# A new order of the key, score and context steps in the small-head attention of a four-layer block

## The chip, the cores and the metric

The kernel runs on one core of one Trainium2 chip. The metric is the device time of one execution in microseconds (us), the median of several. Engines are named TensorE (PE; PEld are its weight loads), VectorE (DVE), ScalarE (ACT), GpSimd (POOL) and SyncE (SP).

## The reference

Two sequences of 512 tokens, 512 wide, pass through four parts, each with a layer norm ahead and a residual added: attention with dequantized 4-bit weights (32 heads of 128), a mixture of eight low-rank experts, attention with 32 small heads, and the experts again. The change touches the third part alone:

```python
# D_MODEL 512, N_HEADS 32, N_KV_HEADS 8, D_HEAD 16, GROUP 4, B 2, T 512
qg = q.reshape(B, N_KV_HEADS, GROUP, T, D_HEAD)
att = jnp.einsum('bhgqd,bhkd->bhgqk', qg, k) / math.sqrt(D_HEAD)
att = jnp.where(causal[None, None, None], att, -jnp.inf)
probs = jax.nn.softmax(att, axis=-1)
ctx = jnp.einsum('bhgqk,bhkd->bhgqd', probs, v)
out = ctx.reshape(B, N_HEADS, T, D_HEAD).transpose(0, 2, 1, 3).reshape(B, T, D_MODEL)
return out @ Wo
```

## The kernel before, in words

Every engine has its own program, written out in the order in which the engine works it off; they wait for each other on counting semaphores. The small-head attention works on 16 sets (SETS): set q is one of the eight key heads with its four query heads, for one of the two sequences. For each set there are the following pieces of work.

- Score steps `b_scores(q, c, i)`: TensorE multiplies queries by keys in query rows (L1308) and adds the causal mask by matmuls with `sel` (L1293), for the pair c of query heads (c is 0 or 1; the two heads of a pair lie on two halves of 64 rows). i is the tile of queries: i = 3 is 512 keys wide, i = 1 256, and i = 2 does tiles 2 and 0 together. The step exists only for the row maxima: `b_max` on VectorE reduces it (L1911 and L1912 for i = 2, L1914 for i = 3 and 1). The steps take turns on two pairs of banks of the accumulation memory, in the order of the list `B_STEPS`; a step waits until VectorE has read the step two places before it.
- The turn of the maxima `b_turn_max(q)`: once all six score steps of a set are reduced, GpSimd splits the maxima into three bf16 terms in five small operations (`b_split`, L662 to L670), TensorE turns them (L1320), and VectorE copies them out (`b_max_out`, L1921). It has a place in `B_STEPS` as well.
- Key steps `b_keys(q, step)`, step 0 to 4: TensorE computes the scores again, now with keys on the rows (L1327), subtracts the turned maxima by a matmul (L1332) and adds the mask (L1293). A step fills two of three banks; `b_exps` on ScalarE turns each bank into exponentials in `pt` (L743, L747), ten loads for a set. A key step waits until the exponentials of the loads up to two before its first one are done.
- The product with V, `b_pv(q, kt)`, kt 0 to 3 (L1384), float32, in four column strips of 32 in one bank. kt = 0 waits for all ten exponentials of the set, and for VectorE's work on the context before it in the same bank. After kt = 3, `b_ctx_out` on ScalarE copies the context out (L753), `b_ctx_turn` on TensorE turns it (L1394), and `b_ctx` on VectorE divides by the sums (L1896, L1898).

The work is staged over sets: in iteration q of the loop, TensorE does the key steps of set q, the score steps (1, 2) and (1, 1) and the turn of the maxima of set q + 1, the score steps (0, 2), (0, 3), (0, 1) and (1, 3) of set q + 2, the product with V of set q - 1, and turns the context of set q - 2. All of this is an order written out by hand, one for each engine. The score steps of VectorE are in the order of `B_STEPS`, as `bs_ps` and `bs_read` count them.

```python
                at = STEP_AT[q, c, i]
                if at >= 2:
                    pe.wait_ge(bs_read, at - 1)
```

is the wait of a score step, and

```python
                load = LOADS * q + 2 * step
                heads = range(2)
                out_at = [key_bank(load + f) for f in heads]
                if load >= 2:
                    pe.wait_ge(bexp, load - 1)
```

that of a key step.

Of the kernel before, what the change touches and what calls it, by code (L numbers as in the profile page):

```python
# [28 lines left out]
ST = S // P  # L29
# [76 lines left out]
SETS = 2 * KV_HEADS  # L106
B_STEPS = [(0, 0, 3), (0, 0, 2), (0, 0, 1), (0, 1, 3)]
for _q in range(SETS):
    B_STEPS += [(_q, 1, 2)]
    B_STEPS += [(_q + 1, 0, 2), (_q + 1, 0, 3)] if _q + 1 < SETS else []  # L110
    B_STEPS += [(_q, 1, 1)]
    B_STEPS += [(_q + 1, 0, 1), (_q + 1, 1, 3)] if _q + 1 < SETS else []
    B_STEPS += [(_q, "max", 0)]
STEP_AT = {step: i for i, step in enumerate(B_STEPS)}
KEY_BANKS = (4, 6, 7)

# [4 lines left out]
LOADS = 10  # L121
# [49 lines left out]
def build(nc, t_in, out):  # L171
    ctx = ExitStack()
    with ctx:
# [155 lines left out]
        def key_bank(load):  # L329

            return bank[KEY_BANKS[load % 3]]
# [348 lines left out]
        def _(act):  # L680
# [53 lines left out]
            def b_exps(q, which):  # L734


                home = GROUP * (q % 2)
                for i in which:
                    act.wait_ge(bk_ps, LOADS * q + i + 1)
                    ps = key_bank(LOADS * q + i)  # L740
                    if i < 8:
                        f, part, c = i % 2, i // 2 % 2, i // 4
                        act.activation(pt[:, home + 2 * c + f, part * S:(part + 1) * S], ps, ACT.Exp,  # L743
                                       scale=c_score_b[:, 0:1]).then_inc(bexp, 1)
                    else:
                        f = i - 8
                        act.activation(pt[:, home + f:home + f + 3:2, 2 * S:TRI], ps.rearrange("p (c n) -> p c n", c=2),  # L747
                                       ACT.Exp, scale=c_score_b[:, 0:1]).then_inc(bexp, 1)
# [217 lines left out]

            for q in range(SETS + 2):
                if q < SETS:
                    b_exps(q, range(LOADS - 1))
                if 1 <= q <= SETS:  # L970
                    b_ctx_out(q - 1)
                if q < SETS:
                    b_exps(q, range(LOADS - 1, LOADS))
            for t in range(NT):
                m_high(NT + t, 1.0)
            experts(1)
# [3 lines left out]
        def _(pe):  # L980
# [316 lines left out]
            def b_scores(q, c, i):  # L1297


                j, b = q // 2, q % 2  # L1300
# [3 lines that stand above are left out]
                tiles = ((2, P), (0, 0)) if i == 2 else ((i, 0),)  # L1304
                for ti, o in tiles:
                    for f in range(2):
                        rows = slice(f * P // 2, (f + 1) * P // 2)
                        pe.matmul(bank[2 * (at % 2) + f][:, o:o + (ti + 1) * P],  # L1308
                                  qt_b[rows, 2 * j + c, b * S + ti * P:b * S + (ti + 1) * P],
                                  kt_b[rows, j, b * S:b * S + (ti + 1) * P], start=True, stop=False)  # L1310
                    mm = b_mask(0, [bank[2 * (at % 2) + f][:, o + ti * P:o + (ti + 1) * P] for f in range(2)])
                mm.then_inc(bs_ps, 1)

            def b_turn_max(q):

                at = STEP_AT[q, "max", 0]
                pe.wait_ge(bs_read, at - 1)
                pe.wait_ge(bsplit_done, q + 1)
                for i in range(ST):
                    mm = pe.matmul(bank[2 * (at % 2)][:, i * P:(i + 1) * P], m_stack[:, i], ident_b[:], start=True,  # L1320
                                   stop=True)
                mm.then_inc(bs_ps, 1)
# [11 lines left out]
            def b_keys(q, step):  # L1334
# [10 lines that stand above are left out]
                if step == 4:  # L1345
                    pieces = ((0, 2, 0), (1, 2, 2 * P))
                else:
                    c = step // 2
                    pieces = ((c, 1, 0), (c, 3, 3 * P)) if step % 2 else ((c, 0, 0),)
                for c, kt, o in pieces:  # L1350
                    for f in heads:
                        key_scores(q, c, f, kt, out_at[f][:, o:o + S - kt * P])
                    if step == 0:
                        pe.wait_ge(bs_read, STEP_AT[q, "max", 0] + 1)
                    for f in heads:
                        less_max(q, c, f, kt, out_at[f][:, o:o + S - kt * P])
                    mm = b_mask(1, [out_at[f][:, o:o + P] for f in heads])
                mm.then_inc(bk_ps, 2)
# [14 lines left out]
            def b_pv(quad, kt):  # L1373


                j, b = quad // 2, quad % 2
                if kt == 0:
                    if quad:
                        pe.wait_ge(bctx, quad)
                    pe.wait_ge(bexp, LOADS * (quad + 1))  # L1380
                w = S - kt * P
                for hh in range(GROUP):
                    rows = slice(hh * P // GROUP, (hh + 1) * P // GROUP)
                    mm = pe.matmul(bank[CTX_BANK][rows, kt * P:S], bv[:, b * ST + kt, j * B_VD:j * B_VD + P // GROUP],  # L1384
                                   pt[:, GROUP * b + hh, T_OFF[kt]:T_OFF[kt] + w], start=(kt == 0),
                                   stop=(kt == ST - 1))
                if kt == ST - 1:
                    mm.then_inc(bctxt_ps, 1)
# [8 lines left out]
            for q in range(-1, SETS + 2):  # L1397
                here = 0 <= q < SETS
                ahead = q + 1 < SETS
                ahead2 = q + 2 < SETS  # L1400
                back = 1 <= q <= SETS
                if ahead:
                    b_scores(q + 1, 1, 2)
                if here:
                    b_keys(q, 0)
                if q >= 2:
                    b_ctx_turn(q - 2)
                if ahead2:
                    b_scores(q + 2, 0, 2)
                    b_scores(q + 2, 0, 3)  # L1410
                if here:
                    b_keys(q, 1)
                if back:
                    b_pv(q - 1, 0)
                if here:
                    b_keys(q, 2)
                if ahead:
                    b_scores(q + 1, 1, 1)
                if back:
                    b_pv(q - 1, 1)  # L1420
                if here:
                    b_keys(q, 3)
                if ahead2:
                    b_scores(q + 2, 0, 1)
                    b_scores(q + 2, 1, 3)
                if back:
                    b_pv(q - 1, 2)
                if here:
                    b_keys(q, 4)
                if ahead:  # L1430
                    b_turn_max(q + 1)
                if back:
                    b_pv(q - 1, 3)

            turn(NT, ctx_b[:, 0], bctx, 2 * KV_HEADS - 1)
            for t in range(NT):
# [10 lines left out]
        def _(dve):  # L1447
# [455 lines left out]
            def b_max(q, c, i):  # L1903

                at = STEP_AT[q, c, i]
                two = banks[:, 2 * (at % 2):2 * (at % 2) + 2]
                dve.wait_ge(bs_ps, at + 1)
                if i == 2 and c == 0 and q >= 2:
                    dve.wait_ge(bsplit_done, q - 1)
                if i == 2:  # L1910
                    dve.tensor_reduce(smax_b[:, q % 2, c, :, 2], two[:, :, P:4 * P], AX, ALU.max)  # L1911
                    last = dve.tensor_reduce(smax_b[:, q % 2, c, :, 0], two[:, :, 0:P], AX, ALU.max)  # L1912
                else:
                    last = dve.tensor_reduce(smax_b[:, q % 2, c, :, i], two[:, :, 0:(i + 1) * P], AX, ALU.max)  # L1914
                last.then_inc(bs_read, 1)
# [10 lines left out]
            for q in range(-1, SETS + 2):  # L1926
                ahead = q + 1 < SETS
                ahead2 = q + 2 < SETS
                if ahead:
                    b_max(q + 1, 1, 2)  # L1930
                if q >= 2:
                    b_ctx(q - 2)
                if ahead2:
                    b_max(q + 2, 0, 2)
                    b_max(q + 2, 0, 3)
                if ahead:
                    b_max(q + 1, 1, 1)
                if ahead2:
                    b_max(q + 2, 0, 1)
                    b_max(q + 2, 1, 3)  # L1940
                if ahead:
                    b_max_out(q + 1)
            m_low(NT, 1.0)
            y_adds(NT, 1.0, c_out_b, 3)
            experts(1, None)
# [82 lines left out]
```

## Time and profile before

| | |
|---|---|
| time, median of 3 runs | 1054.89 us (1051.13 to 1055.22) |
| the profiled execution | 1051.13 us, span 1049.3 us |
| TensorE busy | 972.3 us, 93% |
| VectorE busy | 793.0 us, 76% |
| ScalarE busy | 622.8 us, 59% |
| GpSimd busy | 578.9 us, 55% |
| small-head attention, first score step to last context | 813.3 to 970.5 us |

The span is the time from the first to the last instruction that the profiler recorded; the execution's own time is 1.8 us longer. Shares of busy time are means over the whole program. Matmuls are pipelined and their ends are modelled, so the start of the next block of matmuls is the better mark of how long one took.

### The profile page before, as it was taken

What the parts mean: (1) busy time and instruction counts of PE and PEld (TensorE: products, weight loads), DVE (VectorE), ACT (ScalarE), POOL (GpSimd) and SP (SyncE); (2) the same over time, 40 slices, a digit from 0 to 9 for tenths busy, and PEclk for the clock granted to TensorE, in tenths of its full rate; (3) what the DMA queues carried; (4) which work ended last, traced back from release to release, by engine and by line L of the source; (5) the groups of instructions that cost most, each with busy time, mean ns of one, the idle gap of its engine ahead of it and who ended that gap; (6) DMA issues with size and microseconds to landing.
All of it is one profiled execution on the core that took longest, in us unless ns stands there. A gap on an engine that the chain in (4) does not pass through costs nothing.

```text
span 1049.3 us, 21660 instructions
## 1 busy us (share of the span) xinstructions
PE 972.3 (93%) x7971; PEld 546.7 (52%) x7971; DVE 793.0 (76%) x1613; ACT 622.8 (59%) x1362; POOL 578.9 (55%) x569
## 2 busy tenths in 40 slices
PE   3588999999999999999999999878988699998998
PEld 1255555555555555555555555435555355554554
DVE  5977787887886887877887888766877788883744
ACT  2267766666666666675665764634457488887231
POOL 3877876876876876867867765132755011110111
PEclk9999999999999999999999999989999699999999
DMA  7174364375374384464484463410000000000002
GB/s 282 52 196 134 73 196 132 76 196 129 78 196 128 61 213 115 78 191 117 84 196 113 93 157 103 123 26 1 1 2 1 1 3 3 2 2 2 1 2 81
DMA packets 179897, 95.52 MB, mean 91 GB/s; under 512 B 168032, under 2 KB 168544, under 8 KB 175200
## 3 DMA queue, kind: packets, MB, share of 16 engines
q1 hardware_dynamic: 170016, 49.64, 21.8%
q10 hardware_dynamic: 9792, 44.59, 12.7%
q8 instruction: 69, 1.13, 0.4%
q14 instruction: 20, 0.16, 0.0%
HBM read 50.17 MB, written 2.10 MB: 50 GB/s over the span
## 4 chain that ended last, share of the span: by engine, by line
PE 78%; DVE 8%; POOL 5%; issue 4%; ACT 4%; DMA 1%; SPq 0%; ACTq 0%; POOLq 0%; DVEq 0%
PE bank L983 15%; PE bank L985 15%; PE bank L984 15%; PE bank L1384 4%; PE bank L1070 3%; PE bank L1071 3%; PE bank L1072 3%; PE bank L1091 3%; PE bank L1092 3%; PE bank L1093 3%; PE bank L1327 2%; PE bank L1308 2%; PE bank L1332 2%; PE bank L1293 1%; PE bank L1073 1%
## 5 line engine op out<-in xcount | busy, mean ns | idle before, releaser
L498 POOL TENSOR_TENSOR rt<-rt 128x512 f32<-128x512 f32 x80 | 101.0, 1266 | 148.6 <-DVE rt L1567 148.6
L1597 DVE SCALAR_TENSOR_TENSOR bw_hi<-bank,rden,bw_hi 128x128 f16<-128x128 f32 (+3 forms) x256 | 123.3, 545 | 60.4 <-ACT bw_hi L762 60.4
L731 ACT ACTIVATE bank<-bank,shift,c_score 128x128 f32<-128x128 f32 (+3 forms) x256 | 147.2, 604 | 2.1
L762 ACT ACTIVATE bw_hi<-bank,rden 128x128 f16<-128x128 f32 (+3 forms) x256 | 114.0, 529 | 30.5 <-DVE rden L1590 30.5
L1581 DVE TENSOR_REDUCE smax<-bank 128x1 f32<-128x512 f32 (+3 forms) x256 | 109.4, 483 | 26.3 <-PE bank L1073 24.9
L726 ACT ACTIVATE shift<-smax,c_score 128x4 f32<-128x4 f32 x64 | 19.0, 297 | 154.0 <-DVE smax L1581 154.0
L983 PE MATMUL bank<-xt,wq_hi 128*128 128x512 f16 x256 | 97.6, 381 | 2.5 <-DVE rt L1567 2.3
L743 ACT ACTIVATE pt<-bank,c_score_b 128x512 f32<-128x512 f32 x128 | 81.0, 686 | 28.6 <-PE bank L1293 28.6
L983 PE MATMUL bank<-wo_hi,arena 128*128 128x512 f16 x256 | 97.3, 380 | 0.4 <-DVE x L1609 0.4
L984 PE MATMUL bank<-xt,wq_hi 128*128 128x512 f16 x256 | 97.5, 381 | 0.0
L985 PE MATMUL bank<-xt,wq_lo 128*128 128x512 f16 x256 | 97.3, 380 | 0.0
L984 PE MATMUL bank<-wo_lo,arena 128*128 128x512 f16 x256 | 97.3, 380 | 0.0
L985 PE MATMUL bank<-wo_hi,arena 128*128 128x512 f16 x256 | 97.3, 380 | 0.0
L505 POOL TENSOR_TENSOR arena<-rt,arena 128x512 f16<-128x512 f32 x80 | 92.2, 1156 | 5.7 <-ACT arena L715 5.7
L1070 PE MATMUL bank<-arena 128*128 128x512 f16 (+3 forms) x256 | 77.6, 303 | 15.7 <-DVE bw_hi L1597 7.9
L1565 DVE TENSOR_TENSOR rt<-bank,sin_a 64x512 f32<-64x512 f32 x80 | 55.5, 693 | 39.1 <-PE bank L985 38.3
L1091 PE MATMUL bank<-bw_lo,arena 128*128 128x512 f16 (+3 forms) x256 | 77.2, 302 | 7.0 <-DMA bw_lo<-bw_hi 7.0
L1071 PE MATMUL bank<-arena 128*128 128x512 f16 (+3 forms) x256 | 77.7, 304 | 0.0
L1072 PE MATMUL bank<-arena 128*128 128x512 f16 (+3 forms) x256 | 77.7, 304 | 0.0
L1092 PE MATMUL bank<-bw_lo,arena 128*128 128x512 f16 (+3 forms) x256 | 77.3, 302 | 0.0
L1093 PE MATMUL bank<-bw_lo,arena 128*128 128x512 f16 (+3 forms) x256 | 74.0, 302 | 0.0
L1914 DVE TENSOR_REDUCE smax_b<-bank 128x2 f32<-128x1024 f32 (+1 forms) x64 | 58.8, 954 | 16.4 <-PE bank L1293 16.3
(234 smaller groups left out, 2656.8 us busy)
## 6 DMA issues: line engine op xcount, KB each, us to landing
qcode<-in_q_codes ACTq DMA_DIRECT2D x8, 1024.0 KB, 5.0
qscale<-in_q_scales ACTq DMA_DIRECT2D x8, 1024.0 KB, 7.5
ocode<-in_o_codes ACTq DMA_DIRECT2D x7, 1024.0 KB, 5.0
oscale<-in_o_scales ACTq DMA_DIRECT2D x7, 1024.0 KB, 8.5
kvcode<-in_k_codes ACTq DMA_DIRECT2D x8, 256.0 KB, 7.6
kvcode<-in_v_codes ACTq DMA_DIRECT2D x8, 256.0 KB, 7.9
kvscale<-in_k_scales ACTq DMA_DIRECT2D x8, 256.0 KB, 8.2
kvscale<-in_v_scales ACTq DMA_DIRECT2D x8, 256.0 KB, 8.9
```

The lines of the kernel that those rows point to most:

```text
L731: act.activation(a_rows(i, s), a_rows(i, s), ACT.Exp, bias=shift[:, s % 2, c:c + 1], scale=c_score[:, 0:1], accum_out=bank[3][:, SUMS_AT + ...
L762: act.activation(p_row[:, s % 2, HI_AT[i]:HI_AT[i] + P_STEP * i + 1:P_STEP], turned_back(i, s), ACT.Copy, scale=rden[:, s % 2, c:c + 1]).t ...
L983: pe.matmul(out_ap, a_hi, b_hi, start=(k == 0), stop=False)
L984: pe.matmul(out_ap, a_hi, b_lo, start=False, stop=False)
L985: return pe.matmul(out_ap, a_lo, b_hi, start=False, stop=(stop and k == n - 1))
L1070: pe.matmul(o_ap, q_hi[:, s, qs], k_hi[:, b, 0:w], start=True, stop=False)
L1071: pe.matmul(o_ap, q_hi[:, s, qs], k_lo[:, b, 0:w], start=False, stop=False)
L1072: pe.matmul(o_ap, q_lo[:, s, qs], k_hi[:, b, 0:w], start=False, stop=False)
L1091: pe.matmul(o_ap, v_hi[:, b, vs], hi, start=(kt == 0), stop=False)
L1092: pe.matmul(o_ap, v_hi[:, b, vs], lo, start=False, stop=False)
L1581: dve.tensor_reduce(smax[:, s % 2, c:c + 1], bank[bk][:, o:o + (i + 1) * P], AX, ALU.max).then_inc(smax_done, 1)
L1597: dve.scalar_tensor_tensor(out=p_row[:, s % 2, LO_AT[i]:LO_AT[i] + P_STEP * i + 1:P_STEP], in0=turned_back(i, s), scalar=rden[:, s % 2, c: ...
```

## The change

The list of steps and the loops of TensorE, VectorE and ScalarE get another order; the operations stay. `B_STEPS` and TensorE's and VectorE's loops have the score steps (1, 2) and (1, 1) of set q + 1 next to each other, then (0, 3) and (0, 2) of set q + 2, the turn of the maxima, and (0, 1) and (1, 3). On TensorE kt 1, 2 and 3 of the product with V follow each other. ScalarE copies the context out ahead of its last two exponentials of a set, not its last one. VectorE's wait for the split of two sets before moves with the score step that is now first.

```diff
 for _q in range(SETS):
-    B_STEPS += [(_q, 1, 2)]
-    B_STEPS += [(_q + 1, 0, 2), (_q + 1, 0, 3)] if _q + 1 < SETS else []
-    B_STEPS += [(_q, 1, 1)]
+    B_STEPS += [(_q, 1, 2), (_q, 1, 1)]
+    B_STEPS += [(_q + 1, 0, 3), (_q + 1, 0, 2)] if _q + 1 < SETS else []
+    B_STEPS += [(_q, "max", 0)]
     B_STEPS += [(_q + 1, 0, 1), (_q + 1, 1, 3)] if _q + 1 < SETS else []
-    B_STEPS += [(_q, "max", 0)]
...
                 if q < SETS:
-                    b_exps(q, range(LOADS - 1))
+                    b_exps(q, range(8))
                 if 1 <= q <= SETS:
                     b_ctx_out(q - 1)
                 if q < SETS:
-                    b_exps(q, range(LOADS - 1, LOADS))
+                    b_exps(q, range(8, LOADS))
...
+                if here:
+                    b_keys(q, 0)
                 if ahead:
                     b_scores(q + 1, 1, 2)
                 if here:
-                    b_keys(q, 0)
+                    b_keys(q, 1)
+                if ahead:
+                    b_scores(q + 1, 1, 1)
                 if q >= 2:
                     b_ctx_turn(q - 2)
                 if ahead2:
-                    b_scores(q + 2, 0, 2)
                     b_scores(q + 2, 0, 3)
                 if here:
-                    b_keys(q, 1)
+                    b_keys(q, 2)
                 if back:
                     b_pv(q - 1, 0)
-                if here:
-                    b_keys(q, 2)
+                if ahead2:
+                    b_scores(q + 2, 0, 2)
                 if ahead:
-                    b_scores(q + 1, 1, 1)
-                if back:
-                    b_pv(q - 1, 1)
+                    b_turn_max(q + 1)
                 if here:
                     b_keys(q, 3)
                 if ahead2:
                     b_scores(q + 2, 0, 1)
-                    b_scores(q + 2, 1, 3)
                 if back:
-                    b_pv(q - 1, 2)
+                    for kt in range(1, ST):
+                        b_pv(q - 1, kt)
                 if here:
                     b_keys(q, 4)
-                if ahead:
-                    b_turn_max(q + 1)
-                if back:
-                    b_pv(q - 1, 3)
+                if ahead2:
+                    b_scores(q + 2, 1, 3)
...
-                if i == 2 and c == 0 and q >= 2:
+                if i == 3 and c == 0 and q >= 2:
                     dve.wait_ge(bsplit_done, q - 1)
...
                 if ahead:
                     b_max(q + 1, 1, 2)
+                    b_max(q + 1, 1, 1)
                 if q >= 2:
                     b_ctx(q - 2)
                 if ahead2:
+                    b_max(q + 2, 0, 3)
                     b_max(q + 2, 0, 2)
-                    b_max(q + 2, 0, 3)
                 if ahead:
-                    b_max(q + 1, 1, 1)
+                    b_max_out(q + 1)
                 if ahead2:
                     b_max(q + 2, 0, 1)
                     b_max(q + 2, 1, 3)
-                if ahead:
-                    b_max_out(q + 1)
```

## Rows read from the trace of the kernel before

**Rows 1.** Busy time in windows: PE, PEld, DVE, ACT, POOL, PEclk, DMA share, GB/s.
```profile
813.00:816.00 3.00, 1.16 (x14) 0.68 (x14) 2.04 (x3) 2.96 (x7) 0.09 (x1) 1.00 0.02 5
819.00:822.00 3.00, 2.07 (x27) 1.04 (x24) 3.00 (x5) 2.36 (x4) 0.00 (x0) 0.50 0.00 0
837.00:840.00 3.00, 2.41 (x52) 1.55 (x50) 2.96 (x4) 2.39 (x5) 0.62 (x3) 1.00 0.00 0
```

**Rows 2.** Timeline of weight loads over one iteration, first of each block: start, duration.
```profile
880.19 0.23 PEld L1320 LDWEIGHTS bank<-ident_b,m_stack 128*128 128x128 bf16 x4
880.52 0.16 PEld L1384 LDWEIGHTS bank<-pt,bv 128*32 128x32 f32 x8
880.87 0.10 PEld L1308 LDWEIGHTS bank<-kt_b,qt_b 64*128 64x128 f16 x2 [0.20 <-DVE smax_b L1914]
...
881.20 0.10 PEld L1327 LDWEIGHTS bank<-qt_b,kt_b 64*128 64x128 f16 x2
...
881.80 0.42 PEld L1394 LDWEIGHTS bank<-ident,ctx_t 128*128 128x128 f32 x4
882.39 0.10 PEld L1308 LDWEIGHTS bank<-kt_b,qt_b 64*128 64x128 f16 x2 [0.17 <-issue]
...
883.03 0.10 PEld L1327 LDWEIGHTS bank<-qt_b,kt_b 64*128 64x128 f16 x2
...
883.71 0.16 PEld L1384 LDWEIGHTS bank<-pt,bv 128*32 128x32 f32 x8
884.70 0.10 PEld L1327 LDWEIGHTS bank<-qt_b,kt_b 64*128 64x128 f16 x2 [0.84 <-ACT pt L743]
...
885.18 0.10 PEld L1308 LDWEIGHTS bank<-kt_b,qt_b 64*128 64x128 f16 x2
...
885.47 0.16 PEld L1384 LDWEIGHTS bank<-pt,bv 128*32 128x32 f32 x8
886.25 0.10 PEld L1327 LDWEIGHTS bank<-qt_b,kt_b 64*128 64x128 f16 x2 [0.62 <-ACT pt L743]
...
886.79 0.10 PEld L1308 LDWEIGHTS bank<-kt_b,qt_b 64*128 64x128 f16 x2
...
887.35 0.16 PEld L1384 LDWEIGHTS bank<-pt,bv 128*32 128x32 f32 x8
887.92 0.10 PEld L1327 LDWEIGHTS bank<-qt_b,kt_b 64*128 64x128 f16 x2 [0.41 <-ACT pt L743]
...
888.58 0.23 PEld L1320 LDWEIGHTS bank<-ident_b,m_stack 128*128 128x128 bf16 x4
```

**Rows 3.** Timeline of ScalarE in the same iteration, exponentials after K1 and K2.
```profile
883.82 1.27 ACT L743 ACTIVATE pt<-bank,c_score_b 128x512 f32<-128x512 f32 x2 [0.48 <-PE bank L1293]
885.41 1.26 ACT L743 ACTIVATE pt<-bank,c_score_b 128x512 f32<-128x512 f32 x2 [0.33 <-PE bank L1293]
```

**Rows 4.** Timeline at the end of the stage, exponentials and key steps.
```profile
948.33 0.10 PEld L1327 LDWEIGHTS bank<-qt_b,kt_b 64*128 64x128 f16 x2
```
```profile
953.93 1.27 ACT L743 ACTIVATE pt<-bank,c_score_b 128x512 f32<-128x512 f32 x2 [0.35 <-PE bank L1293]
```
```profile
954.67 0.10 PEld L1327 LDWEIGHTS bank<-qt_b,kt_b 64*128 64x128 f16 x2 [0.69 <-ACT pt L743]
```

**Rows 5.** Timeline of VectorE and GpSimd in the iteration of rows 2.
```profile
887.19 1.83 DVE L1914 TENSOR_REDUCE smax_b<-bank 128x2 f32<-128x512 f32 x2 [0.92 <-PE bank L1293]
...
887.61 0.23 POOL L670 TENSOR_TENSOR m_stack<-low_b,one 128x16 bf16<-128x16 f32 x1
```

**Rows 6.** Timeline at the start of the stage, a score step read and the next one.
```profile
820.18 0.95 DVE L1911 TENSOR_REDUCE smax_b<-bank 128x2 f32<-128x768 f32 x1
821.04 0.42 DVE L1912 TENSOR_REDUCE smax_b<-bank 128x2 f32<-128x256 f32 x1
...
821.51 0.10 PEld L1308 LDWEIGHTS bank<-kt_b,qt_b 64*128 64x128 f16 x2 [0.85 <-DVE smax_b L1912]
```

**Rows 7.** The chain that ended last, at the last set's product with V.
```profile
966.04 2.40 PE bank L1384 x32
```

## The prediction

> **What bounds the kernel now.** I read the page first: one core, TensorE 93% busy over the span. The diff touches one stage, so I cut the span into windows around it [rows 1] and then read TensorE's weight loads in order of time for one iteration [rows 2]; the reader is to see there where each block of matmuls starts. I write K0 to K4 for the key steps of a set, S12 for the score step (1, 2) and so on, T for the turn of a context, M for the turn of the maxima, P0 to P3 for the four parts of the product with V. The iteration from one M to the next takes 888.58 - 880.19 = 8.39 us, and every block starts where the one before it has gone through:
>
> M 0.33, P3 0.35, S12 0.33, K0 0.60, T 0.59, S02 with S03 0.64, K1 0.68, P0 0.99, K2 0.48, S11 0.29, P1 0.78, K3 0.54, S01 with S13 0.56, P2 0.57, K4 0.66. Sum 8.39.
>
> Two facts are hidden in these numbers. K1 and K3 are the same work, yet K1 takes 0.68 with P0 behind it and K3 0.54 with a score step behind it: going from the 64-row form of matmuls to the 128-row form costs 0.14 (K0 0.60 against K2 0.48, 0.12; I use 0.13). The four P blocks hold the cost of going back. And the rows name ScalarE as releaser ahead of K2, K3 and K4, but they don't wait for it: ScalarE's exponentials started 0.88 ahead of K2 and 0.84 ahead of K3 [rows 2, 3], while 0.74 is enough at the end of the stage, where TensorE has run out of other work (953.93 to 954.67 [rows 4]). So in steady state TensorE's own queue sets the pace, but with only 0.10 to 0.14 us to spare on the loop through ScalarE.
>
> That loop is: a key step starts, 0.71 (K2: 884.70 to 885.41) or 0.79 (K1: 883.03 to 883.82) later its first exponential starts [rows 2, 3], and 0.74 after that the next key step may start, as there are three banks and a step takes two. Two key steps in a row can't start closer than 1.45 (after K0, K2) or 1.52 (after K1, K3, K4, taking 0.78). The order before keeps them 1.55 to 1.83 apart.
>
> **The change part by part.** No instruction is added or removed, no DMA moves, and the semaphore counts stay; only the orders on TensorE, VectorE and ScalarE change. TensorE's new iteration is K0 S12 K1 S11 T S03 K2 P0 S02 M K3 S01 P1 P2 P3 K4 S13. I lay it out from the same rows, start to start (S11 and S01 0.16, that is 0.29 less a change of form; S03 and S13 0.27, that is 0.56 less 0.13 and 0.16).
>
> 1. K4 to K0. Between them only S13: 0.54 + 0.27 = 0.81. The loop asks 1.52. TensorE stands 0.71.
> 2. K0 to K1. Only S12: 0.48 + 0.33 = 0.81, the loop asks 1.45. TensorE stands 0.64.
> 3. K1 to K2. 0.54 + S11 0.16 + change of form 0.13 + T 0.59 + S03 0.27 = 1.69. Above 1.52, no wait.
> 4. K2 to K3. 0.48 + 0.13 + P0 0.99 + S02 0.33 + 0.13 + M 0.33 = 2.39. No wait on ScalarE. P0 asks that VectorE has written the context that T turned: T starts 0.16 + 0.13 after the end of K1, VectorE works 0.71 us on it, and this comes out level with P0's start, within 0.1.
> 5. K3 to K4. S01 writes the banks that S02 used, so it waits until VectorE has reduced S02. S02 starts 0.48 + 0.13 + 0.99 = 1.60 after K2; VectorE starts on a score step its own time plus 0.24 later (S01: 886.79 + 0.16, then 887.19 [rows 2, 5]), so at 2.17; the two reductions of such a step take 821.46 - 820.18 = 1.28, and TensorE starts 0.05 after [rows 6]: 3.50. The work of K3 ends at 2.39 + 0.54 = 2.93, so TensorE stands 0.57. Then S01 0.16, change 0.13, and P1, P2, P3 together: 0.78 + 0.57 + 0.35 less what lies between them. At the end of the stage all four in a row take 2.40 [rows 7], against 2.69 apart, 0.10 for each join, so 1.50 for three. K4 starts at 3.50 + 0.16 + 0.13 + 1.50 = 5.29 after K2, 2.90 after K3.
>
> The iteration: 1.52 + 1.45 + 1.69 + 2.39 + 2.90 = 9.95 us, 1.56 more than before: 1.92 us of standing, less 0.39 for three changes of form saved (11 to 8), about 0.2 for the joins, and some 0.2 that the rounding and the return from P0 leave. The orders on the other engines cost nothing by themselves: ScalarE copies the context ahead of exponentials 8 and 9, in the time in which it would wait for K4 anyhow (P3 ends as K4 begins, the copy takes 0.60, the first exponential of K4 comes 0.78 later; without that cover it would add up to 0.6 on K4 to K0). GpSimd's split of the maxima ends at 887.84, 2.66 after S11 began [rows 2, 5]; what waits for it is M, and that now comes 0.16 + 0.13 + 0.59 + 0.27 + 0.48 + 0.13 + 0.99 + 0.33 + 0.13 = 3.21 after S11, so 0.5 are left. The wait of VectorE that moves from S02 to S03 is for a split that ended an iteration ago; if not, all later reductions would queue behind it.
>
> Between K0 of set 1 and of set 14 lie 13 such iterations: 13 x 1.56 = +20.3. The edges: the first M no longer stands behind the reductions of S01 and S13 of set 1, but set 0 has the longer loop, about -0.8 (bounds -1.5 and +1). From K0 of set 14 to the last P0 the trace has 966.04 - 948.33 = 17.71 us [rows 4, 7]. The new order: set 14 without the scores ahead of it 1.45 + 1.52 + (0.48 + 0.13 + 0.99 + 0.33) + (0.54 + 0.13 + 1.50) + 1.52 = 8.6; set 15 1.52 + 1.52 + (0.48 + 0.13 + 0.99) + 2.17 = 6.8 until K4, and after K4 the two last exponentials (0.78 + 0.74 + 0.6) beside the turn of context 14 and VectorE's work on it, some 2.3 us: 17.7, no difference. In all +19.5 us.
>
> The profiled execution took 1051.13 us, so 1070.6 on its own basis; it was the fastest of three, 3.8 below the median of 1054.89. On the median's basis it is **1074 us**.
>
> The row first: K1 against K3, 0.14 for leaving the 64-row form [rows 2]. The Trainium skill says of the same thing (TensorEngine Tiling (Array Packing), Key Properties) that changing the tiling mode, not merely the tile, drains TensorE; by that rule alone, with the three changes saved and no wait, the kernel would be faster, the second rival below, while with the row's 0.14 the sum above stands.
>
> **The rivals.**
> - *Only part of the standing appears.* If S02 is reduced in time (VectorE starts earlier, or K3 comes later for another reason), 0.57 falls away: 13 x 0.99 - 0.8 = +12.1, 1067. If only that one stands and the loop does not bind, 13 x (1.56 - 1.35) - 0.8 is +2. Against both: each step is a row.
> - *Faster.* The blocks themselves sum to 2.58 (K) + 1.52 (S) + 0.59 + 0.33 + 0.99 + 1.50 + 4 x 0.13 = 8.03, 0.36 under 8.39. If the key steps could follow each other with nothing between (the loop is not 1.45 and 1.52 but under 0.9) and S01 found its banks free, it would be 13 x -0.36 = -4.7, 1050. It decides at a standing of 0.36 per iteration; the rows of the end of the stage, where TensorE stands 0.69 ahead of such a step with nothing else to do [rows 4], speak against.
> - *The clock falls.* TensorE's clock was granted at 1.00 (2.4 GHz) in 3 us with 80% busy, and was at 0.50 (1.2 GHz) 3 us after a stretch at 39% [rows 1]. The new iteration leaves it some 80% busy, near to the first. At 1.2 GHz an iteration would be PE work of about 8 + 7 = 15 us, 5 more; two to five of those before it recovers give +10 to +25 more, 1084 to 1100.
>
> **How the numbers follow.** Forecast 0.73; part of the standing 0.13 (1056 to 1068); clock 0.08; faster 0.04; no net change, the standing just paid by the saved changes, 0.02. A sum of 17 to 21 comes from moving the latencies 0.05 and the change of form 0.03 either way, and the runs of one kernel spread by 4: 1068 to 1077. The range reaches to the first rival and the near end of the clock case: 1062 to 1081. Over 0.5% (about what a measurement of this kernel tells from none): faster 0.04, same 0.04, slower 0.92.
>
> **What would show it.** K0 of one set to K0 of the next 9.9 to 10.0 us; weight loads ahead of K0 and K1 waiting for ScalarE's exponentials some 35 times for 0.6 to 0.7 beyond the work; a wait of S01 on the reduction L1912 (0.5 us, 14 times), new in its place; P1, P2, P3 as one block of 1.5. Wrong it would be if K0 started under 1.4 after K4, or if VectorE were already done with S02 when K3 ends, or if the clock row showed 0.50 after set 1.

## The result, and the profile after

The changed kernel takes **1072.55 us** (median of 4 runs, 1069.70 to 1072.94) against 1054.94 for the kernel before (median of 4, one run more than was shown ahead): 17.6 us more, ratio 1.017 with a 95% interval of 1.0141 to 1.0199. The forecast was 1074, +19.5. The profiled execution took 1071.69 us, span 1069.8, against 1051.13 and 1049.3 before.

Between the two profiles 2.6 us of the 20.5 lie ahead of the change, where the programs are alike: the first score step starts at 813.34 before and at 815.94 after (over the ten profiles of this case it lies between 813.3 and 817.3, so this part is spread from one execution to the next). From there to the last row of weight loads for the product with V it is 967.57 - 813.34 = 154.23 us before and 988.14 - 815.94 = 172.20 after: **+17.97 us**. What follows the stage is the same to 0.1 us. So the stage holds the whole of what the change does.

First the chain that ended last, cut to a stretch of the steady part (share of the stretch by line), before (846 to 946 us) and then after (846 to 966).

```profile
by line: PE bank L1384 32.1%; PE bank L1327 16.9%; PE bank L1308 16.2%; PE bank L1332 13.0%; PE bank L1293 11.1%; PE bank L1394 7.0%; PE bank L1320 4.0%
```

```profile
by line: PE bank L1383 24.5%; PE bank L1326 13.2%; PE bank L1307 10.6%; DVE smax_b L1909 10.4%; PE bank L1331 8.7%; PE bank L1292 7.0%; ACT pt L742 7.0%; ACT pt L746 7.0%; PE bank L1393 5.9%; DVE smax_b L1910 3.7%; issue 2.2%
```

Before, the chain is TensorE alone. After, 14.1% of it is VectorE's reduction of the score steps for i = 2 (L1909, L1910) and 14.0% ScalarE's exponentials (L742, L746).

Then the timeline of TensorE's weight loads over one iteration of the changed kernel, the first row of each block, as in [rows 2]. The lines have moved by one: L1326 is a key step, L1307 a score step, L1393 T, L1319 M, L1383 P.

```profile
880.14 0.10 PEld L1326 LDWEIGHTS bank<-qt_b,kt_b 64*128 64x128 f16 x2 [0.63 <-ACT pt L746]
...
880.62 0.10 PEld L1307 LDWEIGHTS bank<-kt_b,qt_b 64*128 64x128 f16 x2
...
881.59 0.10 PEld L1326 LDWEIGHTS bank<-qt_b,kt_b 64*128 64x128 f16 x2 [0.57 <-ACT pt L742]
...
882.13 0.10 PEld L1307 LDWEIGHTS bank<-kt_b,qt_b 64*128 64x128 f16 x2
...
882.42 0.42 PEld L1393 LDWEIGHTS bank<-ident,ctx_t 128*128 128x128 f32 x4
883.01 0.10 PEld L1307 LDWEIGHTS bank<-kt_b,qt_b 64*128 64x128 f16 x2 [0.17 <-issue]
...
883.27 0.10 PEld L1326 LDWEIGHTS bank<-qt_b,kt_b 64*128 64x128 f16 x2
...
883.90 0.16 PEld L1383 LDWEIGHTS bank<-pt,bv 128*32 128x32 f32 x8
884.89 0.10 PEld L1307 LDWEIGHTS bank<-kt_b,qt_b 64*128 64x128 f16 x2 [0.84 <-issue]
...
885.33 0.23 PEld L1319 LDWEIGHTS bank<-ident_b,m_stack 128*128 128x128 bf16 x4
885.66 0.10 PEld L1326 LDWEIGHTS bank<-qt_b,kt_b 64*128 64x128 f16 x2
...
886.79 0.10 PEld L1307 LDWEIGHTS bank<-kt_b,qt_b 64*128 64x128 f16 x2 [0.52 <-DVE smax_b L1910]
...
887.07 0.16 PEld L1383 LDWEIGHTS bank<-pt,bv 128*32 128x32 f32 x8
...
888.50 0.10 PEld L1326 LDWEIGHTS bank<-qt_b,kt_b 64*128 64x128 f16 x2 [0.20 <-issue]
...
890.01 0.10 PEld L1326 LDWEIGHTS bank<-qt_b,kt_b 64*128 64x128 f16 x2 [0.63 <-ACT pt L746]
```

K0 to K0 takes 890.01 - 880.14 = 9.87 us; over the 13 iterations from set 1 to set 14 the mean is 9.86 (840.86 to 968.98), against 8.39 before. TensorE stands, that is, it waits with nothing to do, at the three places of the forecast: K0 starts 1.51 after K4 (888.50), K1 1.45 after K0, and S01 at 886.79 waits for L1910. From 840 to 990 us the view of waits lists 36 waits of a key step's weight loads for L742 and L746, and 14 of a score step's for L1910, 0.5 us each. ScalarE in the same iteration, and VectorE's reduction of S02:

```profile
886.44 1.27 ACT L742 ACTIVATE pt<-bank,c_score_b 128x512 f32<-128x512 f32 x2 [1.18 <-PE bank L1292]
888.64 0.60 ACT L752 ACTIVATE ctx_t<-bank 128x512 f32<-128x512 f32 x1 [0.93 <-PE bank L1383]
889.27 1.26 ACT L746 ACTIVATE pt<-bank,c_score_b 128x512 f32<-128x512 f32 x2
```

```profile
885.45 0.96 DVE L1909 TENSOR_REDUCE smax_b<-bank 128x2 f32<-128x768 f32 x1 [0.47 <-PE bank L1292]
886.32 0.42 DVE L1910 TENSOR_REDUCE smax_b<-bank 128x2 f32<-128x256 f32 x1
```

The first exponential of K4 starts at 889.27 and K0 0.74 later. VectorE was idle for 0.47 before it could begin on S02, ended at 886.74, and S01 started at 886.79. So VectorE and ScalarE idle and TensorE stands in the same iteration: nobody is full, each waits in turn.

The clock, in windows of the changed kernel that answer to [rows 1]:

```profile
816.00:819.00 3.00, 0.78 (x11) 0.37 (x10) 1.64 (x3) 2.96 (x7) 0.00 (x0) 1.00 0.02 5
825.00:828.00 3.00, 1.77 (x26) 1.04 (x24) 2.78 (x5) 0.00 (x0) 0.15 (x1) 0.50 0.00 0
834.00:837.00 3.00, 3.00 (x44) 1.72 (x40) 2.53 (x4) 1.57 (x4) 0.86 (x4) 0.50 0.02 5
840.00:843.00 3.00, 2.04 (x52) 1.24 (x46) 2.33 (x3) 2.53 (x4) 0.00 (x0) 1.00 0.00 0
846.00:966.00 120.00, 103.25 (x1850) 59.42 (x1848) 90.51 (x135) 83.67 (x134) 14.05 (x60) 1.00 0.01 2
```

It is 1.2 GHz in the same place of the stage as before (after a stretch with 0.78 us of matmuls in 3), back at 2.4 GHz by 840, and it stays there with TensorE 86% busy.

### The profile page after: what moved, and what is told of

It reads as the page before. It is cut to its first block, busy times and chain, and to the rows that moved or that the text cites. A ratio compares the mean times of both kernels' runs of the same rounds, so it can differ in the third digit from the quotient of the medians.

```text
span 1069.8 us, 21660 instructions
## 1 busy us (share of the span) xinstructions
PE 977.9 (91%) x7971; PEld 551.0 (52%) x7971; DVE 793.5 (74%) x1613; ACT 624.7 (58%) x1362; POOL 579.0 (54%) x569
## 3 DMA queue, kind: packets, MB, share of 16 engines
q8 instruction: 69, 1.13, 0.5%
## 4 chain that ended last, share of the span: by engine, by line
PE 75%; DVE 9%; POOL 5%; ACT 5%; issue 4%; DMA 1%; SPq 0%; ACTq 0%; POOLq 0%; DVEq 0%
PE bank L982 15%; PE bank L983 15%; PE bank L984 15%; PE bank L1383 4%; PE bank L1069 3%; PE bank L1070 3%; PE bank L1071 3%; PE bank L1090 3%; PE bank L1091 3%; PE bank L1092 3%; PE bank L1326 2%; PE bank L1307 1%; DVE smax_b L1909 1%; PE bank L1331 1%; ACT pt L742 1%
## 5 line engine op out<-in xcount | busy, mean ns | idle before, releaser
L742 ACT ACTIVATE pt<-bank,c_score_b 128x512 f32<-128x512 f32 x128 | 81.0, 684 | 38.8 <-PE bank L1292 38.8
L1090 PE MATMUL bank<-bw_lo,arena 128*128 128x512 f16 (+3 forms) x256 | 77.2, 302 | 7.0 <-DMA bw_lo<-bw_hi 7.0
L1912 DVE TENSOR_REDUCE smax_b<-bank 128x2 f32<-128x1024 f32 x64 | 60.9, 954 | 23.3 <-PE bank L1292 22.4
L1091 PE MATMUL bank<-bw_lo,arena 128*128 128x512 f16 (+3 forms) x256 | 77.3, 302 | 0.0
L661 POOL TENSOR_TENSOR m_stack<-smax_b,one 128x16 bf16<-128x16 f32 x16 | 3.7, 232 | 134.2 <-DVE smax_b L1912 134.2
```

The lines of the kernel that those rows point to most:

```text
L1090: pe.matmul(o_ap, v_hi[:, b, vs], hi, start=(kt == 0), stop=False)
L1091: pe.matmul(o_ap, v_hi[:, b, vs], lo, start=False, stop=False)
```

## The experiments

The theory: TensorE's own queue sets the pace before; the new order adds two waits in the loop through ScalarE (K4 to K0, K0 to K1) and one wait for VectorE's reduction of S02 (ahead of S01), and all else is TensorE's work, start to start. The rivals: that an order on another engine or a wait of another kind does it, and that the fewer changes of form are what counts. Each kernel below was profiled and timed with the kernel before on the same chip (medians of before 1053.67 for the first four, 1053.96 for the last four). "Iteration" is K0 to K0, the mean of the 13 from set 1 to set 14.

### 1. The changed kernel with ScalarE's old order

```diff
-                    b_exps(q, range(8))
+                    b_exps(q, range(LOADS - 1))
...
-                    b_exps(q, range(8, LOADS))
+                    b_exps(q, range(LOADS - 1, LOADS))
```

> The changed kernel with ScalarE's old order: the context copy between exponentials 8 and 9, not ahead of 8. Theory (the loop through ScalarE sets K0 and K1): the copy now stands between exponential 8 and the first exponential of K0, 0.49 us in a queue that was only 0.3 ahead, so K0 to K1 grows from 1.45 to about 1.65 and the iteration from 9.87 to about 10.07; some 3 to 4 us slower than the changed kernel, about 1076. Rival (ScalarE has slack enough, the orders on TensorE and VectorE are all that counts): iteration 9.87, 1072 to 1073.

Measured: 1076.24 us, ratio to before 1.0216 (1.0192 to 1.0239; one of its four executions took 5635.61 us and is not in the ratio). Iteration 10.04, K0 to K1 1.64 or 1.65 from set 2 on. ScalarE in one iteration, then the key steps K0 and K1 it lets go:

```profile
889.26 0.59 ACT L752 ACTIVATE ctx_t<-bank 128x512 f32<-128x512 f32 x1
889.74 0.69 ACT L746 ACTIVATE pt<-bank,c_score_b 128x512 f32<-128x512 f32 x1
890.31 1.28 ACT L742 ACTIVATE pt<-bank,c_score_b 128x512 f32<-128x512 f32 x2
```

```profile
889.41 0.10 PEld L1326 LDWEIGHTS bank<-qt_b,kt_b 64*128 64x128 f16 x2 [0.63 <-ACT pt L746]
...
891.06 0.10 PEld L1326 LDWEIGHTS bank<-qt_b,kt_b 64*128 64x128 f16 x2 [0.77 <-ACT pt L742]
```

K0 at 889.41 could have had its first exponential at 890.12 (0.71 later); with the copy in the queue it starts at 890.31, and K1 follows at 891.06. The edit on ScalarE belongs with the new order and saves it 0.18 us an iteration, 2.4 us over the 13. The stage of this profile is longer than the changed kernel's by 5.6 us. Of the rest, 1.6 us lie between K0 of set 14 and the last set's P0, where the turn of context 14 now waits for the later copy (2.00 us after K4 of set 15, not 0.79), and 1.5 us in the last set's product with V, which takes 3.5 us from its first to its last weight load, not 2.0: there TensorE's clock was granted at 0.50, that is 1.2 GHz (989 to 992 us), after a stretch (985 to 989) with 2.10 us of matmuls in 4. So a small part of the clock rival does appear here, at the end of the stage and not in the iterations.

### 2. The changed kernel with S02 ahead of P0

```diff
+                if ahead2:
+                    b_scores(q + 2, 0, 2)
                 if back:
                     b_pv(q - 1, 0)
-                if ahead2:
-                    b_scores(q + 2, 0, 2)
```

> The changed kernel with score step (0,2) put ahead of P0, all else as changed. Theory (S01 waits for VectorE's reduction of S02, which starts late because S02 stands behind P0): the wait of S01 goes, K3 to K4 falls from 2.84 to about 2.4, K2 to K3 loses one change of form (2.39 to 2.25), iteration 9.87 to about 9.32, kernel about 1065. Rival (VectorE is the bound there, S02 would be read no sooner): only the 0.13 for the change of form, iteration 9.74, 1071.

Measured: 1063.47 us, ratio 1.0092 (1.0073 to 1.0110). Iteration 9.28. K3, S01 and the P block behind it:

```profile
883.91 0.10 PEld L1326 LDWEIGHTS bank<-qt_b,kt_b 64*128 64x128 f16 x2
...
884.60 0.10 PEld L1307 LDWEIGHTS bank<-kt_b,qt_b 64*128 64x128 f16 x2
884.88 0.16 PEld L1383 LDWEIGHTS bank<-pt,bv 128*32 128x32 f32 x8
```

VectorE now starts on S02 at 883.27, straight behind S03, and ends it at 884.55, so S01 comes 0.69 after K3, not 1.13: 0.15 of the standing is left. K3 to K4 falls from 2.84 to 2.40 and K2 to K3 from 2.40 to 2.27. The last, 0.13, is one change of form less, the same pieces otherwise: P0 and M now follow each other, and the 64-row form is left once between K2 and K3, not twice. The Trainium skill says (TensorEngine Tiling (Array Packing), Key Properties) that a change of tiling mode drains TensorE; this pair of kernels agrees in that such a change takes time, 0.13 us here. One move takes back 7.3 of the 18.0 us that the stage had lost.

### 3. The kernel before with K0 ahead of S12

```diff
+                if here:
+                    b_keys(q, 0)
                 if ahead:
                     b_scores(q + 1, 1, 2)
-                if here:
-                    b_keys(q, 0)
```

> The kernel before with one swap on TensorE, K0 ahead of the score step (1,2), nothing else. Theory of the ScalarE loop alone: K4 to K0 falls from 1.67 to the floor 1.51 and K0 to K1 takes the rest, iteration 8.39 to about 8.5. Theory of both waits: S03 stands two places behind S12 in the two score banks, S12 starts 0.48 later after K0 and its reduction takes 0.57 + 1.28 + 0.05 until S03 may start, so TensorE stands nearly 1 us ahead of S03, K0 to K1 about 2.8, iteration about 9.2, kernel 1066 to 1068. Rival (the slack of 0.1 to 0.2 us is all that is lost): 1056 to 1057.

Measured: 1068.15 us, ratio 1.0136 (1.0117 to 1.0154). Iteration 9.17: K4 to K0 1.51, K0 to K1 2.77. Around S03, VectorE and then TensorE:

```profile
883.72 0.96 DVE L1911 TENSOR_REDUCE smax_b<-bank 128x2 f32<-128x768 f32 x1 [0.88 <-PE bank L1293]
884.60 0.42 DVE L1912 TENSOR_REDUCE smax_b<-bank 128x2 f32<-128x256 f32 x1
```

```profile
885.07 0.10 PEld L1308 LDWEIGHTS bank<-kt_b,qt_b 64*128 64x128 f16 x2 [0.48 <-DVE smax_b L1912]
885.33 0.10 PEld L1327 LDWEIGHTS bank<-qt_b,kt_b 64*128 64x128 f16 x2
```

Two neighbours swapped, the same work, the same waits in the code, and 14 us are lost, most of it to one wait. K4 to K0 fell to its floor, as the loop through ScalarE asks; the 0.93 by which K0 to K1 grew is the score banks': VectorE idles 0.88 for S12, reads it until 885.02, and S03, two places behind it, starts at 885.07. (S12 starts 0.59 after K0 and not 0.48, as K0's second matmul waits for VectorE's copy of the turned maxima.) The 13 iterations make 10.1 us; another 3.4 us lie in the iteration of set 0, 12.16 us against 8.81. There the clock has a part: in this profile it was still granted at 1.2 GHz from 834 to 843 us, where the kernel before had 2.4 GHz (0.98 from 834 to 837, 1.00 from 837 on), and K2 to K3, K3 to K4 and K4 to K0 of set 0 took 1.4 us more in all, which they don't in later sets. Whether the swap keeps the clock low for longer is not shown.

### 4. The kernel before with the edit on ScalarE alone

```diff
-                    b_exps(q, range(LOADS - 1))
+                    b_exps(q, range(8))
...
-                    b_exps(q, range(LOADS - 1, LOADS))
+                    b_exps(q, range(8, LOADS))
```

> The kernel before with the one edit on ScalarE alone: the context copy ahead of exponential 8. Theory: in the old order P3 stands behind K4 and the turn of the maxima, so the copy can start only 1.1 us after K4, and exponential 8, which K0 waits for, is queued behind it: K4 to K0 grows from 1.67 to about 2.7, iteration to about 9.35, kernel about 1068. Rival (ScalarE is 80% busy, so the order of one copy is hidden): no change, 1055.

Measured: 1066.93 us, ratio 1.0124 (1.0101 to 1.0148). Iteration 9.38, K4 to K0 2.71, K0 to K1 1.78 against 1.84, the others as before.

```profile
888.02 0.60 ACT L753 ACTIVATE ctx_t<-bank 128x512 f32<-128x512 f32 x1 [1.11 <-PE bank L1384]
888.51 1.26 ACT L747 ACTIVATE pt<-bank,c_score_b 128x512 f32<-128x512 f32 x2
```

```profile
889.24 0.10 PEld L1327 LDWEIGHTS bank<-qt_b,kt_b 64*128 64x128 f16 x2 [0.97 <-ACT pt L747]
```

ScalarE stands for 1.11 us at the head of its queue for a copy whose input comes after M and P3, with K4's exponentials ready behind it. The edit that saves 0.18 us an iteration in the new order costs 0.99 in the old one: an order on one engine has no price of its own.

### 5. The kernel before with P3 behind P2

```diff
                     b_pv(q - 1, 2)
+                    b_pv(q - 1, 3)
                 if here:
                     b_keys(q, 4)
                 if ahead:
                     b_turn_max(q + 1)
-                if back:
-                    b_pv(q - 1, 3)
```

> The kernel before with P3 moved to stand right behind P2, ahead of K4: one change of form fewer and one join. Theory of the loops: TensorE's own work falls by about 0.15 to 0.2, but K4 to K0 has now too little between (1.3 us against 1.51) and K3 to K4 grows by 0.22, so the iteration grows from 8.39 to about 8.55, kernel 1056 to 1058. Rival by changes of form alone: iteration 8.2, kernel about 1052.

Measured: 1055.23 us (10 runs), ratio 1.0016 (1.0001 to 1.0032). Iteration 8.51: K3 to K4 and K4 to K0 are 1.89 and 1.51, K0 to K1 1.89. A change of form is saved (P2 and P3 take 0.78 together, 0.57 + 0.35 apart), yet the kernel is no faster: K4, M and S12 fill 0.66 + 0.33 + 0.33 = 1.32 us, so K0 stands 0.19, and its second matmul stands once more, since VectorE's copy of the turned maxima now ends later than K0 needs it:

```profile
882.70 0.10 PEld L1327 LDWEIGHTS bank<-qt_b,kt_b 64*128 64x128 f16 x2
883.02 0.10 PEld L1332 LDWEIGHTS bank<-m_turned,sel 64*128 64x128 bf16 x2 [0.23 <-DVE m_turned L1920]
```

This speaks against the rival that counts changes of form alone, which would have given 8.2 us. In this profile too the clock was granted at 1.2 GHz in the last set's product with V (968 to 971 us, after 3 us with 1.29 of matmuls), which cost that execution another 1.5 us (3.47 from first to last weight load against 1.98 before).

### 6 and 7. Half exponentials, in both kernels

From set 2 on each exponential covers half of its columns; the other half of the tile keeps older values, so part of the softmax is left out. The last two exponentials of a set are halved in the same way, behind the cut. In the changed kernel and in the kernel before:

```diff
-                        act.activation(pt[:, home + 2 * c + f, part * S:(part + 1) * S], ps, ACT.Exp,
+                        w = S if q < 2 else S // 2
+                        act.activation(pt[:, home + 2 * c + f, part * S:part * S + w], ps[:, 0:w], ACT.Exp,
                                        scale=c_score_b[:, 0:1]).then_inc(bexp, 1)
...
```

> The changed kernel with exponentials of half the columns from set 2 on (the other half of each tile keeps old values; the output is not the reference's). Each exponential is about 0.22 us shorter. Theory: K0 and K1 wait for ScalarE, so K4 to K0 falls from 1.51 to about 1.3 and K0 to K1 from 1.45 to about 1.24, nothing else moves: iteration 9.87 to about 9.45, kernel about 1067. Rival (the standing has another cause, VectorE or the turn): no change, 1072.

> The kernel before with the same half exponentials from set 2 on (same part left out). Theory (TensorE's own queue sets the pace before, the loop through ScalarE has 0.1 to 0.16 to spare): iteration stays 8.39 within 0.05; about 1 us may be won at the end of the stage. Rival (the rows that name ScalarE as releaser ahead of K2, K3 and K4 are true waits): up to 5 x 0.2 us less for each iteration, kernel down to about 1042.

Measured, changed kernel: 1065.81 us, ratio to before 1.0110 (1.0083 to 1.0138), iteration 9.52, K4 to K0 1.30, K0 to K1 1.24, each 0.21 less, as expected. But K2 to K3 grew from 2.40 to 2.46: P0 comes 0.69 after K2 (880.93 to 881.62), not 0.63, as VectorE ends the context ahead of it at 881.14 + 0.42 = 881.56. This is the place that the prediction called level within 0.1; with the loops 0.4 shorter it begins to bind.

Measured, kernel before: 1051.91 us (10 runs), ratio 0.9984 (0.9969 to 0.9999), iteration 8.39, the same as with whole exponentials; the stage is 1.1 us shorter, nearly all of it behind K0 of set 14 (18.7 us to the last weight load against 19.7), as expected. The view of waits for a stretch of the steady part, before and with half exponentials:

```profile
PEld bank L1327 <- ACT pt L743: 21.0, 34, 0.8
```

```profile
PEld bank L1330 <- ACT pt L744: 21.0, 34, 0.8
```

The exponentials end 0.2 us earlier and the "wait for ScalarE" is the same 21.0 us, so it is not a wait for ScalarE. What it is, the changed kernel shows: there S02 stands behind P0, with no wait for ScalarE, and its weight load has the same 0.84 us of idle ahead of it ("issue" at 884.89). The weight loads behind P0 come only when P0 has gone through, whatever the next block is.

### 8. An order found by the same rules

I laid out another order by the rules that experiments 1 to 4 had borne out; its forecast was fixed together with those of 5 to 7, before any of these four had run: T S12 K0 S11 P0 K1 S02 P1 K2 S13 P2 S01 K3 P3 M S03 K4, with `B_STEPS` and VectorE's loop in the same order, and the context copy ahead of exponential 7. Of ScalarE and the list:

```diff
     B_STEPS += [(_q, 1, 2)]
-    B_STEPS += [(_q + 1, 0, 2), (_q + 1, 0, 3)] if _q + 1 < SETS else []
     B_STEPS += [(_q, 1, 1)]
-    B_STEPS += [(_q + 1, 0, 1), (_q + 1, 1, 3)] if _q + 1 < SETS else []
+    B_STEPS += [(_q + 1, 0, 2)] if _q + 1 < SETS else []
+    B_STEPS += [(_q + 1, 1, 3)] if _q + 1 < SETS else []
+    B_STEPS += [(_q + 1, 0, 1)] if _q + 1 < SETS else []
     B_STEPS += [(_q, "max", 0)]
+    B_STEPS += [(_q + 1, 0, 3)] if _q + 1 < SETS else []
...
-                    b_exps(q, range(LOADS - 1))
+                    b_exps(q, range(7))
```

> Another order of the same pieces, laid out by the same rules (a key step at least 1.45 or 1.52 after the last, no score step nearer than its reduction allows): T S12 K0 S11 P0 K1 S02 P1 K2 S13 P2 S01 K3 P3 M S03 K4, the context copy ahead of exponential 7. Theory: spacings 1.76, 1.76, 1.60, 1.61, 1.58, iteration 8.33 against 8.39, kernel about 2 us faster than before, 1053. Rival (some wait that the rules lack): 1056 or more.

Measured: **1051.48 us** (12 runs) against 1053.96 for the kernel before on the same chip (29 runs), ratio 0.9974 (0.9960 to 0.9988). Iteration 8.34, spacings from K0 on 1.77, 1.78, 1.59, 1.62, 1.58. It beats both kernels, by a quarter of a percent over the one before: 13 x 0.05 in the iterations, and the rest at the stage's ends (K0 of set 14 to the last row of weight loads for P 17.85 against 19.24 us, K0 of set 0 to K0 of set 1 8.15 against 8.81). The 0.7 us between K0 of set 0 and of set 1 may be in part the clock's: K0 of set 0 comes at 830.4 in the kernel before, where the clock was at 1.2 GHz until 834, and here at 833.5, and the window from 834 to 837 shows 0.89.

## Why the prediction was right

The time fell in the range, 1.5 us below the forecast of 1074. The change itself was forecast at +19.5 us and came out at +17.6 between the medians, +17.97 in the stage. Step by step:

- **K4 to K0, K0 to K1.** Forecast 1.52 and 1.45, measured 1.51 and 1.45. The price came from the end of the stage, where TensorE had no other work; experiment 1 moves ScalarE's copy and in the iteration moves only K0 to K1; experiment 6 shortens the exponentials and moves both by 0.21, and besides them K2 to K3 by 0.06.
- **K1 to K2, K2 to K3.** Forecast 1.69 and 2.39, measured 1.68 and 2.39.
- **K3 to K4.** Forecast 2.90, measured 2.84. S01 came 3.52 after K2 where 3.50 was forecast. The term that was mis-sized is the block P1, P2, P3: 1.50 forecast, 1.43 measured (887.07 to 888.50). I had taken 0.10 for a join from the row at the end of the stage, a busy time with a modelled end set against times from start to start. Two joins save 0.27, and the one of experiment 5 0.14: each about the price of one change of form.
- **The iteration.** 9.95 forecast, 9.86 measured. From K0 of set 1 to K0 of set 14 that is 128.12 us against 109.10, +19.0 in place of +20.3.
- **The way from the standing to the sum** was told badly: the prediction set against 1.92 us of standing 0.39 for changes of form and another 0.2 for the joins, and then needed "some 0.2" to come out. The joins are part of the changes of form, counted twice. The sum did not rest on that sentence. Measured: standing 0.70 + 0.64 + 0.59 = 1.93, work 9.87 - 1.93 = 7.94 against 8.39, 0.45 less.
- **The edges.** The start gained 0.97 us (0.8 forecast; from the first score step to K0 of set 1 it is 25.89 before and 24.92 after), and both parts named for it show: K0 of set 0 comes 15.60 us after the first score step against 17.07, and K0 of set 0 to K0 of set 1 takes 9.32 against 8.81. From K0 of set 14 to the last P0 it was 986.61 - 968.98 = 17.63 against 17.71, no difference, as forecast.
- **The clock** did not fall in the new iteration. That rival was given 0.08; the stretch at 1.2 GHz stayed at its place, from before K0 of set 0 into that set. Only in the profiles of experiments 1 and 5 did the clock fall at the end of the stage.
- **Faster by changes of form.** The changes saved are real and have the size forecast, 0.13 for the one of experiment 2, but two of the gaps between key steps were below the floor. Experiment 5 shows the same in small. That one part only of the standing would appear was refuted: all three did.
- **ScalarE's copy at no cost**: right in the new order, where undoing it costs 0.18 us an iteration; it was a gain there and not only nothing. The cover that the prediction counted on was just enough: the copy ends at 888.64 + 0.60 = 889.24 and the exponential behind it starts at 889.27.

What the experiments leave open: the loops were shortened (experiment 6) but a fourth bank for key steps, which would take them away, was not tried, as all eight banks are in use in this stage.

## What to carry to other kernels

When several engines work in fixed orders through a few shared buffers, price a new order start to start: for each reuse of a buffer, the shortest distance between the two steps that use it (producer's time, start of the consumer, its duration, the wake-up), and then see whether the order puts enough other work between them. Two neighbours swapped cost 14 us here with no instruction changed, 10.1 of them in the 13 iterations. Take the floors of such loops from a stretch where the engine had nothing else to do, and test a row that names a releaser by making the releaser faster: if the row stays, it is not the cause.

## What the runs showed of the hardware

- A change between the 64-row form and the 128-row form of matmuls costs 0.13 us (K2 to K3 of the changed kernel 2.40, with one change of form less 2.27; K1 against K3 in the kernel before 0.14); float32 blocks for the product with V that follow each other directly don't pay it (P1, P2, P3 in 1.43 us, 1.70 apart).
- Weight loads behind P0 stood idle for 0.84 us whether a key step or a score step came next. Where a key step came, the profile named ScalarE as releaser, and the total of those waits did not change (21.0 us in 34) with each exponential 0.2 us shorter.
- In the profiles of experiments 1 and 5 the clock fell to 1.2 GHz at the end of the stage, and the last set's product with V took 3.5 us from first to last weight load; at 2.4 GHz it took 2.0 (kernel before and changed kernel).
- An exponential of 128x512 from a bank lets TensorE start 0.74 us after its own start, one of 128x256 about 0.21 less; the reduction of a score step for i = 2 lets it start 1.33 us after its own start (820.18 to 821.51).
